# Reordered front part, values and gates as 16-bit halves, query factors on GpSimd: one fused token mixer, attention and feed-forward layer

## The diff under test

Front: the first weight loads wait until the table `outer` has landed; the three-term split of the parameters moves from VectorE to GpSimd; the 24 matmuls that nobody reads become 16, the first wanted one, 12 more, and the second; VectorE's products are interleaved differently; of the four halves of the normalised rows VectorE makes three and ScalarE one, where it was two and two. Attention: the value copy becomes an fp16 high part (ScalarE) and low part (VectorE), the transposed probabilities get high (ScalarE) and low (GpSimd, VectorE for the last two) parts, and the values product becomes three fp16 terms. The gates are split by GpSimd into halves in place and the cumulation becomes two 16-bit matmuls. The query factor is made by GpSimd in two multiplications; ScalarE's scaling falls away. GpSimd's other work and the weight splits get new places in the order.

```diff
-UNREAD = 24
+UNREAD = 16, 12
-POOL_PER_STEP = 2
-WO_SECOND, WO_RATE = 12, 3
+WO_TURNS = {1 + x // 2: ((x,), (x + 1,)) for x in range(0, WO_EARLY * WO_PARTS, 2)}
+WO_TURNS.update({13: ((16, 17, 18), (19, 20, 21)), 14: ((22, 23), (24,)), 15: ((25, 26), (27,))})
+AUX_TURNS = {9: "ag", 10: "lb"}
+PT_BY_DVE = 2
...
+    def arranged(sp):
+        sp.wait_ge(outer_in, 16)
...
+    def split(pool):
+
+        g = nc.gpsimd
+        pool.wait_ge(link, 1)
+        g.tensor_copy(terms[:, :, 0, :], params).then_inc(pool_link, 1)
+        pool.wait_ge(pool_link, 2)
+        g.tensor_tensor(rest, params, terms[:, :, 0, :], ALU.subtract).then_inc(pool_link, 1)
+        pool.wait_ge(pool_link, 3)
+        g.tensor_copy(terms[:, :, 1, :], rest).then_inc(pool_link, 1)
+        pool.wait_ge(pool_link, 4)
+        g.tensor_tensor(terms[:, :, 2, :], rest, terms[:, :, 1, :], ALU.subtract).then_inc(terms_ready, 1)
...
-        for i in range(UNREAD):
-            last = exponent(i % 2)
-        last.then_inc(logs, 2)
+        for i in range(UNREAD[0]):
+            exponent(1)
+        exponent(0).then_inc(logs, 1)
+        for i in range(UNREAD[1]):
+            last = exponent(1)
+        last.then_inc(logs, 1)
...
         for q in range(CHUNKS):
+            real_first(q)
+            if second is not None:
+                imaginary_sum(q - 1, second)
             real(q)
             if q == 0:
                 reduced(3)
             cosines(q)
-            if q >= APART:
-                imaginary_sum(q)
-
+            second = imaginary_second(q) if q >= APART else None
+        imaginary_sum(CHUNKS - 1, second)
...
+    BY_DVE = [(0, 0), (1, 0), (1, 1)]
...
-        for j in range(2):
-            v.tensor_scalar(xn[:, 0, half(j)], R[0][j][:], mv[:, 0, 0:1], rs[:, 0, :], ALU.subtract, ALU.mult).then_inc(xn_ready[0], 1)
+        for t, j in BY_DVE:
+            dve.wait_ge(rs_ready, t + 1)
+            dve.wait_ge(var_ready, t + 1)
+            nc.vector.tensor_scalar(xn[:, t, half(j)], R[t][j][:], mv[:, t, 0:1], rs[:, t, :], ALU.subtract, ALU.mult).then_inc(xn_dve, 1)
...
-        for j in range(2):
-            nc.scalar.activation(xn[:, 1, half(j)], R[1][j][:], ACT.Identity, bias=shift[:, 1:2], scale=rs[:, 1, :]).then_inc(xn_ready[1], 1)
+        act.wait_ge(shift_ready, 2)
+        nc.scalar.activation(xn[:, 0, half(1)], R[0][1][:], ACT.Identity, bias=shift[:, 1:2], scale=rs[:, 0, :]).then_inc(xn_act, 1)
...
+        def q_decay(n, p):
+            g, t = n // TILES, n % TILES
+            pool.wait_ge(qexp_done, n + 1)
+            pool.wait_ge(eG_done, g + 1)
+            positive(pool, t_done, n - 1)
+            g_.tensor_tensor(QD[:, p], E[:, p], eG[:, g % 2, t, :].unsqueeze(1).broadcast_to([P, GRP, DH]), ALU.mult).then_inc(q_raw, 1)
+            pool.wait_ge(qrs_ready, n + 1)
+            pool.wait_ge(q_raw, n + 1)
+            g_.tensor_tensor(QD[:, p], QD[:, p], qrs[:, p, :].unsqueeze(2).broadcast_to([P, GRP, DH]), ALU.mult).then_inc(q_decayed, 1)
+
+        def g_low(g):
+            pool.wait_ge(gate_ready, g + 1)
+            g_.tensor_tensor(gate_halves[1], gate.rearrange("p t d -> p (t d)"), gate_halves[0], ALU.subtract).then_inc(gate_low, 1)
+
+        def p_low(n, p):
+            if n < STEPS - PT_BY_DVE:
+                pool.wait_ge(pt_high, n + 1)
+                positive(pool, o_done, n - 1)
+                g_.tensor_tensor(PTL[:, p], PT[:, p], PTH[:, p], ALU.subtract).then_inc(pt_low, 1)
+
+        run([("qd", 1), ("gl", None), ("pl", 2)], [("qd", 1), ("pl", 2)], {"qd": q_decay, "gl": g_low, "pl": p_low}, beside)
...
-            mm(G.rearrange("p t d -> p (t d)"), cum[:], gate[:].rearrange("p t d -> p (t d)"), start=True, stop=True,
-               skip_group_check=True).then_inc(G_done, 1)
+            for i in range(2):
+                last = mm(G.rearrange("p t d -> p (t d)"), m.cumb[:], gate_halves[i], start=(i == 0), stop=(i == 1), skip_group_check=True)
+            last.then_inc(G_done, 1)
...
-            for b in range(2):
-                last = mm(OP[b].rearrange("p h t -> p (h t)"), V[own(b), (n // TILES) % 2, n % TILES, :], PT[own(b), p, :],
-                          start=True, stop=True, skip_group_check=True)
+            for i, (x, y) in enumerate(((VH, PTH), (VL, PTH), (VH, PTL))):
+                for b in range(2):
+                    last = mm(OP[b].rearrange("p h t -> p (h t)"), x[own(b), (n // TILES) % 2, n % TILES, :], y[own(b), p, :],
+                              start=(i == 0), stop=(i == 2), skip_group_check=True)
...
-        def q_share(n, p):
-            act.wait_ge(qrs_ready, n + 1)
-            act.wait_ge(qexp_done, n + 1)
-            for h in range(GRP):
-                last = a(E[:, p, h, :], E[:, p, h, :], ACT.Copy, scale=qrs[:, p, h:h + 1])
-            last.then_inc(q_shared, 1)
...
-            a(KV[:, g % 2], KVP, ACT.Copy).then_inc(kv_copied, 1)
+            a(K[:, g % 2], KVP[:, :, 0:DH], ACT.Copy).then_inc(kv_copied, 1)
+            a(VH[:, g % 2], KVP[:, :, DH:KVW], ACT.Copy).then_inc(v_high, 1)
...
+        def p_high(n, p):
+            act.wait_ge(pt_copied, n + 1)
+            positive(act, o_done, n - 1)
+            a(PTH[:, p], PT[:, p], ACT.Copy).then_inc(pt_high, 1)
...
-        run([("qe", 1), ("se", 2), ("qn", 1), ("o", 3), ("kvc", None), ("kg", None), ("tc", 1), ("ke", None), ("d", None)],
-            [("qe", 1), ("se", 2), ("qn", 1), ("o", 3), ("tc", 1)],
+        run([("qe", 1), ("se", 2), ("o", 3), ("kvc", None), ("kg", None), ("tc", 1), ("ke", None), ("ph", 2), ("d", None)],
+            [("qe", 1), ("se", 2), ("o", 3), ("tc", 1), ("ph", 2)],
...
-        run([("qm", 1), ("ss", 2), ("qi", 1), ("qr", 1), ("qd", 1), ("sp", 2), ("kr", None), ("ktl", 1), ("qtl", 1), ("pta", 2)],
-            [("qm", 1), ("ss", 2), ("qi", 1), ("qr", 1), ("kd", None), ("qd", 1), ("sp", 2), ("ktl", 1), ("qtl", 1), ("pta", 2)],
+        run([("qm", 1), ("qi", 1), ("qr", 1), ("ss", 2), ("qs", 1), ("sp", 2), ("kr", None), ("ktl", 1), ("qtl", 1), ("pta", 2), ("vl", None), ("pl", 2)],
+            [("qm", 1), ("qi", 1), ("qr", 1), ("ss", 2), ("qs", 1), ("kd", None), ("sp", 2), ("ktl", 1), ("qtl", 1), ("pta", 2), ("pl", 2)],
...
-            for i, (step, name) in enumerate(((n, "sp"), (n, "pta"), (n + 1, "ss"), (n + 1, "sp"))):
+            for i, (step, name) in enumerate(((n, "qm"), (n, "sp"), (n + 1, "qm"), (n + 1, "sp"))):
...
-            highs.update({(n, "ke"): [(g, 0), (g, 1)], (n + 1, "o"): [(g, 2)], (n + 1, "tc"): [(g, 3)]})
+            for i, place in enumerate(((n, "qe"), (n + 1, "qe"), (n + 1, "o"), (n + 1, "ph"))):
+                highs[place] = [(g, i)]
```

More of the change, by code:

```diff
@@ L228, in inputs @@
         last.then_inc(pool_link, 1)
-        pool.wait_ge(pool_link, 2)
+        pool.wait_ge(pool_link, 5)
         g.tensor_tensor(cf[:, 0], cf[:, 0], prod[:, 0], ALU.subtract)
@@ L365, in reduced, with real_first, real @@
             v.scalar_tensor_tensor(flat(t2[:, chunk(q), :]), flat(c2[:, chunk(q), :]), MAGIC, turns_of[q][:], ALU.subtract, ALU.subtract).then_inc(fine_turns, 1)
-        def real(q):
+        def real_first(q):
             positive(dve, g_re, q)
             v.tensor_tensor(q1, outer_of(0, q), inner(pre_psum, q), ALU.mult)
+        def real(q):
             if q == 0:
@@ L383, in cosines, with imaginary_second, imaginary_sum @@
             v.tensor_tensor(c2[:, chunk(q), :], cos_psum[q], d2[:, chunk(q), :], ALU.mult).then_inc(fine_re, 1)
-        def imaginary_sum(q):
+        def imaginary_second(q):
             dve.wait_ge(g_re, q + 1)
             dve.wait_ge(fine_re, q + 1)
-            after(done(v.tensor_tensor(q4_psum, outer_of(1, q), inner(pre_psum, q), ALU.mult)))
+            return done(v.tensor_tensor(q4_psum, outer_of(1, q), inner(pre_psum, q), ALU.mult))
+        def imaginary_sum(q, second):
+            after(second)
             dve.wait_ge(g_pool, q + 1)
@@ L413, in vector @@
         v.tensor_tensor(den2, w, w, ALU.mult)
+        dve.wait_ge(terms_t, 1)
+        v.tensor_copy(factors_t[0:KT], terms_psum).then_inc(terms_copied, 1)
         dve.wait_ge(dec_done, 1)
@@ L436, in vector @@
         after(powers_done)
+        second = None
         for q in range(CHUNKS):
+            real_first(q)
+            if second is not None:
+                imaginary_sum(q - 1, second)
             real(q)
@@ L441, in vector @@
             cosines(q)
-            if q >= APART:
-                imaginary_sum(q)
-    return dict(multipliers=multipliers, sync=sync, summed=summed, unit=unit, powers=powers, inputs=inputs,
+            second = imaginary_second(q) if q >= APART else None
+        imaginary_sum(CHUNKS - 1, second)
+    return dict(multipliers=multipliers, sync=sync, arranged=arranged, summed=summed, unit=unit, split=split, powers=powers, inputs=inputs,
                 imaginary=imaginary, sines=sines, arguments=arguments, exponents_fine=exponents_fine, tensor=tensor,
@@ L458, in norm_stage @@
```

(105 more changed lines are left out.)

38 lines of the change are left out of this document (12 added, 26 removed).

## The program it belongs to

```python
def _L0_tok_ref(A_abslog, A_phase, C, L):
    A = jnp.exp(A_abslog + 1j * A_phase)
    dtA = jnp.log(A)
    Cc = (C[..., 0] + 1j * C[..., 1]) * (A - 1.0) / dtA
    K = jnp.exp(dtA[:, :, None] * jnp.arange(L))
    return 2.0 * jnp.einsum('chn,hnl->chl', Cc, K).real

def _L0_attn_ref(hidden_states, Wq, Wk, Wv, Wo):     # H, KVH, D, W = 32, 8, 128, 64
    q, k, v = hidden_states @ Wq, hidden_states @ Wk, hidden_states @ Wv
    g = k
    ...
    qs = jax.nn.softmax(q, axis=-1)
    ks_ = jax.nn.softmax(k, axis=-1)
    gs = jax.nn.log_sigmoid(g) / GATE_NORM
    o_lin = gla_scan(qs, ks_, v, gs)                 # S = S * exp(g) + k v;  o = q S
    y = sliding_window_attn(rope(q), rope(k), v)
    o_ = (0.5 * y + 0.5 * o_lin).astype(jnp.bfloat16)
    return o_ @ Wo

h = _L0_tok_ref(L0_tok_A_abslog, L0_tok_A_phase, x, 1024)
h = h + _L0_attn_ref(_layernorm(h), L0_attn_Wq, L0_attn_Wk, L0_attn_Wv, L0_attn_Wo)
h = h + _L0_ffn_ref(_layernorm(h), ...)
```

## The kernel as it stood

| | |
|---|---|
| median of 3 runs | 314.96 us |
| profiled execution, its own time | 314.54 us |
| its span on the slowest core | 312.8 us |
| TensorE busy | 296.8 us (95%) |
| VectorE, ScalarE, GpSimd busy | 242.0, 188.7, 77.1 us |
| chain that ended last, TensorE's share | 85% |
| first projection matmul (L791) starts | 39.10 us |
| busy in the stretch 98 to 114 us: PE, DVE, ACT, POOL | 16.00, 14.24, 14.21, 2.04 us |
| busy in the stretch 82 to 98 us: PE, DVE, ACT, POOL | 16.00, 14.51, 14.14, 5.62 us |

### One profiled run, no edit

The page is one execution under the profiler, slowest core; times in us unless marked ns, Lnnn a source line. Parts: engine busy times, 40 slices in busy tenths (PEclk is TensorE's granted clock), DMA queues, the critical chain, the costliest instruction groups (busy, mean ns, idle before and its releaser), DMA issues.

```text
span 312.8 us, 6157 instructions; the slowest of 8 cores (311.7 to 312.8 us)
## 1 busy us (share of the span) xinstructions
PE 296.8 (95%) x2164; PEld 172.5 (55%) x2164; DVE 242.0 (77%) x439; ACT 188.7 (60%) x584; POOL 77.1 (25%) x75
## 2 busy tenths in 40 slices
PE   0987799999999999999999999999999999999995
PEld 0367674764764855855756656655454444445542
DVE  5897786899899899899899899747564999656331
ACT  6986654579879979889889889856522000021100
POOL 0699910184212231240200000073030000001130
PEclk9999999999999999999999999999999999999999
DMA  5920899997616607606616500699919980000003
GB/s 130 310 74 5 218 304 350 273 339 220 192 68 180 220 6 202 203 1 201 203 13 203 189 3 1 193 296 358 328 56 313 310 291 12 0 0 2 0 2 134
DMA packets 10367, 50.09 MB, mean 160 GB/s; under 512 B 1536, under 2 KB 2176, under 8 KB 8288
## 3 DMA queue, kind: packets, MB, share of 16 engines
q1 hardware_dynamic: 10080, 49.29, 50.6%
q10 hardware_dynamic: 256, 0.40, 0.6%
HBM read 48.64 MB, written 1.05 MB: 159 GB/s over the span
## 4 chain that ended last, share of the span: by engine, by line
PE 85%; DVE 6%; ACT 3%; DMA 2%; POOL 2%; issue 1%; ACTq 0%; DVEq 0%; POOLq 0%
PE bank L1143 18%; PE bank L791 13%; PE bank L792 12%; PE bank L793 12%; PE bank L904 3%; PE bank L887 3%; PE bank L1179 2%; PE bank L1178 2%; PE bank L1180 2%; PE bank L261 2%; PE bank L841 2%; PE bank L843 2%; DMA base_parts<-in_outer 2%; PE bank L284 2%; PE bank L885 2%; DVE group L651 1%
## 5 line engine op out<-in xcount | busy, mean ns | idle before, releaser
L791 PE MATMUL bank<-group,x_high 128*128 128x256 bf16 (+1 forms) x256 | 84.0, 328 | 1.0 <-DVE x_low L554 1.0
L792 PE MATMUL bank<-group,x_high 128*128 128x256 f16 (+1 forms) x256 | 83.8, 327 | 0.0
L793 PE MATMUL bank<-group,x_low 128*128 128x256 bf16 (+1 forms) x256 | 83.8, 327 | 0.0
L651 DVE TENSOR_TENSOR group<-group 128x1536 f16<-128x1536 f32 x24 | 42.6, 1775 | 0.0
L705 POOL TENSOR_TENSOR base_parts<-base_parts 128x512 f16<-128x512 f32 x16 | 22.6, 1437 | 59.8 <-DVE work L1065 59.8
L791 PEld LDWEIGHTS bank<-group,x_high 128*128 128x128 f16 x256 | 24.9, 97 | 21.7 <-issue 8.2
L657 ACT ACTIVATE group<-group 128x1536 bf16<-128x1536 bf16 x24 | 35.3, 1495 | 0.0
L793 PEld LDWEIGHTS bank<-group,x_low 128*128 128x128 f16 x256 | 24.9, 97 | 17.2
L1143 PE MATMUL bank<-group,oT 128*128 128x512 bf16 (+1 forms) x144 | 33.3, 387 | 0.0
L792 PEld LDWEIGHTS bank<-group,x_high 128*128 128x128 f16 x256 | 24.9, 97 | 13.7
L705 POOL TENSOR_TENSOR group<-group 128x512 f16<-128x512 f32 x12 | 12.3, 1052 | 67.5 <-DMA group<-in_wo 52.0
(11 more groups left out here) (198 smaller groups left out, 577.1 us busy)
## 6 DMA issues: line engine op xcount, KB each, us to landing
group<-in_wqkv SPq DMA_DIRECT2D x32, 768.0 KB, 6.2
group<-in_wo SPq DMA_DIRECT2D x9, 1024.0 KB, 13.0
base_parts<-in_wo SPq DMA_DIRECT2D x7, 1024.0 KB, 26.5
group<-in_base SPq DMA_DIRECT2D x8, 512.0 KB, 7.7
out_rows<-h_rows SPq DMA_DIRECT2D x4, 256.0 KB, 2.0
ag<-in_ag SPq DMA_DIRECT2D x1, 544.0 KB, 24.2
bias<-in_base_b SPq DMA_DIRECT2D x1, 512.0 KB, 23.0
lb<-in_lb SPq DMA_DIRECT2D x1, 512.0 KB, 25.4
```

What stands on the lines that cost most here:

```text
L651: nc.vector.tensor_tensor(packed(g, i)[1], words, halves(words)[0], ALU.subtract).then_inc(w_ready, 1)
L791: mm(out, xh[:, c, tok], wv[0], start=(c == first), stop=False, skip_group_check=True)
L792: mm(out, xh[:, c, tok], wv[1], start=False, stop=False, skip_group_check=True)
L793: last = mm(out, xl[:, c, tok], wv[0], start=False, stop=(c == KC - 1), skip_group_check=True)
```

## Measured

Change in run time: +1.4%.

The changed kernel takes 319.47 us, median of 4 runs (319.14 to 319.77), beside 315.13 us for the kernel before (four runs, the three known ones and one more): a ratio of 1.0137, 95% interval 1.0116 to 1.0159. It is slower, by some 4.3 us. The spans of the two profiled executions are 317.4 and 312.8 us.

What follows compares the result with a forecast made beforehand. Behind the front TensorE was taken as the bound, as long as other engines deliver in time. Savings of 1.7 + 3.5 + 1.0 + 0.3 less 1.0 us gave 5.5 us off 314.96: 309.5 us, range 306.0 to 313.3.

Steps and rivals of the forecast that it cites:

- TensorE's savings: In attention: two 16-bit cumulation products for one 32-bit save 1.7 us; overlapping 16-bit values products save a counted 3.5 us.
- The front: Before attention: an earlier table counted at 1.0 us, and normalising as three halves on VectorE worth 0.3 us.
- The charge of 1.0 us for new waits of TensorE: In attention: GpSimd's two query products, about 1.03 us each, and two hops before the values cost 1.0 us.
- The way to slower that was named: GpSimd's products and output-weight splits share a queue; late query factors stop TensorE 0.7 us in 16 steps: about 320.5 us.
- The chances: For the whole kernel: faster 0.8, within 0.5% 0.12, slower 0.08.

## Afterwards

### Why the prediction was wrong

The prediction was 309.5 us (306.0 to 313.3); 319.47 us were measured.

**The main cause.** The change made TensorE's part shorter, but put two weight copies of ScalarE, the score maximum of VectorE and GpSimd's split of two small matrices into places of the engines' fixed orders where TensorE then waits for what stands behind them. Moving just these, with the 16-bit halves and GpSimd's query factor kept, gave 311.94 us, 0.9911 of the kernel before, where the change as it stood gave 1.0137. That is 7.1 us, more than the whole loss of 4.3 us.

**TensorE's savings: right.** The prediction took 1.7 us for two 16-bit cumulation products in place of a 32-bit one, and 3.5 us for the values, from the thought that pairs of products on separate halves of the array's rows overlap. Measured, from start to start of the matmuls, were 2.3 us and 3.2 us. Six values products take 0.43 us where six in series at 0.11 us would take 0.65 us; the two of a pair start 3 ns apart. The Trainium skill ("TensorE: Matmul & The Clock Gate", Part 3 on packing small matmuls) says that matmuls on distinct row groups run concurrently. The 3 ns and the 0.43 us agree.

**The front: right.** It counted 1.0 us for an earlier table and 0.3 us for the normalising; the first projection starts 1.2 us earlier. The first product with the table starts at 6.79 instead of 7.75 us, 1.0 us of it, and is now released by VectorE and no longer by the table's transfer. The three-term split on GpSimd (0.24, 0.65, 0.61 and 0.46 us) ends at 5.38 us, where VectorE had ended it at 5.16 us.

**The charge of 1.0 us for new waits of TensorE: the step that failed.** It was 11.2 us on the slowest core: 9.5 us more of stops and 1.7 us of half clock behind one of them. The prediction looked at engines' busy sums (ScalarE sheds 1.7 us a step) and at the length of the query path, and took TensorE as the bound everywhere because it had hardly waited before. Not waiting is not the same as slack. In an odd step the next transposes need three things that other engines make after the query exponentials: the output copy, the rotated query and the key decay. In the kernel before, the later two of them, key decay and output copy, ended 0.9 us ahead of the transposes in the step looked at (101.26 and 102.20 us). Counted from the gates' cumulation, TensorE now reaches the transposes 0.7 us sooner and the output copy ends 0.8 us later. It ends later because the chain to it had grown: from the first query exponential to the end of that copy ScalarE took 5.45 us instead of 4.39 us. The four scalings that left it had cost 1.32 us on the engine (the prediction's 1.7 us is the sum of times that overlap), and a weight copy of 1.51 us had come in. That gave stops of 0.60 to 1.16 us in seven odd steps, 5.7 us. With the values products of seven odd steps issued twice, 3.1 us more work on TensorE, the time rose by only 0.5 us, within the intervals: the saving in the odd steps bought nothing.

The three places, each changed by itself:

- VectorE made the score maximum behind the query's rotation, so ScalarE stood idle 0.73 us before the score exponentials and the output copy came late. With the maximum first, and the weight copy that stood ahead of those exponentials in an idle gap of the even step, the kernel took 314.86 us (1.0002). These two moves were not tried apart, and part of their gain is that the long stop of the third point below went too.
- ScalarE's fourth weight copy stood behind the probabilities' high half; the next head's projections waited for it six times, 3.0 us. One place earlier: 315.9 us (1.0039).
- GpSimd split the matrix ag (3.95 us) ahead of the low half of the probabilities. The values waited 2.25 us once, and on the slowest core eight matmuls behind the stop ran at 0.43 us instead of 0.22 us, 1.7 us more. Split behind that half: 316.79 us (1.0063).

The gains do not simply add (4.3 + 3.1 + 2.3 = 9.7 us against 7.1 us together), since the first of them also lost the long stop, and since a new stop of 1.5 us appeared in the kernel with all of them.

**The way to slower that was named: near in size, wrong in place.** It put 320.5 us on GpSimd's one queue, which would bring the query factor late in every step. The factor was ready at 98.62 us in an odd step whose transposes started at 100.56 us, and with the factor given back to ScalarE and VectorE the kernel took 337.36 us. GpSimd's queue did matter, but for the probabilities' half behind ag, once. Only in the kernel with all the moves did it bring the query factor late, and there in one step: the factor was ready at 178.72 us, the transposes started at 178.82 us, 1.5 us late. The near agreement of 320.5 and 319.47 us is a coincidence.

**The chances.** Eight per cent for slower was too little for a change that adds two hops before the values and moves work in four ordered queues, beside engines that were busy 14.2 to 14.5 us of 16.

### What to carry to other kernels

Before you count a saving on the busiest engine, look in each step for the wait that would end last if that engine were faster: list what the next instruction needs, when each of these was ready, and what stands ahead of it in its engine's order. A cut of 5.5 us on an engine busy at 95% turned into stops because things that had arrived less than 1 us ahead were now late, while moves in the order alone recovered it and more. Give bulk work (weight splits, copies) to places where its engine is idle, behind whatever another engine is about to wait for.

### What the runs showed of the hardware

- A single stop of 2.25 us in a long stretch of dense matmuls was followed on the slowest core by a lower clock: 512-column matmuls at 0.43 us, the spacing of 1.2 GHz, for some 3.7 us, then 0.22 us again (2.4 GHz). It did not happen on every core. In the three kernels that kept such a stop there (1.9 to 2.2 us in the list of waits: the changed one, the one with the fourth weight copy earlier, the one with the values issued twice) four cores of eight had a granted clock of 0.91 between 160 and 180 us; in the three where it was gone all eight had 1.00. Of the same execution as above, cores 0 and 7 had the same 2.2 us wait, a mean clock of 0.999, and spans of 315.1 and 315.6 us against 317.4 us:

```profile
core 0: 315.1 us, clock 0.999
...
core 2: 317.4 us, clock 0.993
...
core 7: 315.6 us, clock 0.999
```

- VectorE and GpSimd slow each other. VectorE's sum of two 128x512 tiles takes 0.69 us alone and 0.92 to 1.53 us beside GpSimd's product; GpSimd's low half of the probabilities takes from 0.63 to 2.23 us. The Trainium skill ("SBUF — State Buffer", section on SBUF's two separate sides) describes the port pair that the two share as an exclusive lock, so that the later one waits for the whole instruction of the other. The trace agrees to 0.15 us: the sum started at 98.25 us, GpSimd's product ended at 98.62 us, and the sum at 99.17 us, where 0.69 us from that end would give 99.31 us. With all the moves in the order made, the usual odd step still has a stop of 0.47 us before the transposes, behind this sum, which takes 1.40 us there.
